# A state-space scan on one NeuronCore: step size transposed instead of its product with the input, and the scaled rows of the scan shared out anew among three engines

**Profiler page.** The page is one execution under the profiler, slowest core; times in us unless marked ns, Lnnn a source line. Parts: engine busy times, 40 slices in busy tenths (PEclk is TensorE's granted clock), DMA queues, the critical chain, the costliest instruction groups (busy, mean ns, idle before and its releaser), DMA issues. The chain is left out here.

```text
span 1338.2 us, 28802 instructions
## 1 busy us (share of the span) xinstructions
PE 1039.9 (78%) x9883; PEld 874.9 (65%) x9883; DVE 914.6 (68%) x1657; ACT 806.0 (60%) x1817; POOL 868.6 (65%) x822
## 2 busy tenths in 40 slices
PE   5877777777877748888888886037999999999970
PEld 3766565666666636666666664036998998999960
DVE  2889889888798837777777783783555555555434
ACT  4988797887978436666666663123455555554433
POOL 1999999989999836777777773314253473354333
PEclk8898899988889869999999995558999999999995
DMA  3222322223222110111111100104233444343227
GB/s 119 86 90 79 98 88 83 89 72 95 90 82 72 56 30 30 37 38 45 36 36 40 43 26 26 71 1 138 67 97 68 112 96 103 71 96 80 32 24 259
DMA packets 61795, 97.01 MB, mean 72 GB/s; under 512 B 10305, under 2 KB 36514, under 8 KB 59682
## 3 DMA queue, kind: packets, MB, share of 16 engines
q1 hardware_dynamic: 49442, 79.12, 18.2%
q0 software_dynamic: 12288, 17.05, 7.7%
HBM read 74.74 MB, written 21.40 MB: 72 GB/s over the span
## 5 line engine op out<-in xcount | busy, mean ns | idle before, releaser
L455 DVE TENSOR_TENSOR_SCAN scan_state<-scan_decay,scan_drive_ps 128x512 f32<-128x512 f32 x256 | 295.0, 1200 | 47.3 <-PE scan_drive_ps L281 35.3
L541 POOL TENSOR_TENSOR scan_hc<-scan_state,scan_c_sb 128x1024 f32<-128x1024 f32 x128 | 299.3, 2372 | 22.5 <-PE scan_drive_ps L281 16.4
L281 PE MATMUL scan_drive_ps<-all_ident,scan_scaled 128*128 128x128 f32 x1024 | 178.9, 303 | 102.0 <-DVE scan_state L455 59.8
L1595 POOL DMA_INDIRECT acc<-expert_rows,input_lst x64 | 111.3, 1739 | 182.0 <-DVE expert_rows L1724 167.3
L281 PEld LDWEIGHTS scan_drive_ps<-all_ident,scan_scaled 128*128 128x128 f32 x1024 | 126.3, 153 | 148.4 <-DVE scan_state L455 92.3
L1698 DVE TENSOR_TENSOR expert_hid_lo<-expert_hid,expert_hid_hi 128x512 fp32r<-128x512 f32 x128 | 88.6, 692 | 172.4 <-ACT expert_hid_hi L1682 172.4
L1677 ACT ACTIVATE expert_hid<-expert_h_ps,expert_b 128x512 f32<-128x512 f32 x128 | 88.1, 689 | 189.8 <-PE expert_h_ps L565 187.4
L376 ACT ACTIVATE scan_decay<-scan_delta,scan_a_neg 128x508 f32<-128x508 f32 x256 | 168.2, 710 | 12.8 <-DVE scan_state L455 12.8
L292 PE MATMUL scan_y_ps<-all_ident,scan_hc 128*128 128x128 f32 x1024 | 164.7, 288 | 2.6 <-POOL scan_hc L541 2.4
L386 ACT ACTIVATE scan_scaled<-scan_dxT,scan_bT 128x256 f32<-128x256 f32 x384 | 162.7, 498 | 0.0
L563 PE MATMUL expert_o_ps<-weights_w_hi,expert_hid_hi 128*128 128x256 f32 x512 | 143.3, 280 | 3.3 <-DVE expert_hid_lo L1698 3.3
(11 more groups left out here) (207 smaller groups left out, 2408.4 us busy)
## 6 DMA issues: line engine op xcount, KB each, us to landing
scan_c_sb<-rows SPq DMA_DIRECT2D x128, 256.0 KB, 3.1
weights_w<-w SPq DMA_DIRECT2D x16, 1024.0 KB, 4.9
table<-all_row SPq DMA_DIRECT2D x32, 132.0 KB, 1.8
scan_xT<-xT SPq DMA_DIRECT2D x8, 512.0 KB, 4.4
attn_ctxT<-ctxT SPq DMA_DIRECT2D x32, 128.0 KB, 2.5
acc<-all_row SPq DMA_DIRECT2D x32, 128.0 KB, 1.7
final_a<-acc SPq DMA_DIRECT2D x8, 512.0 KB, 7.4
out<-final_o SPq DMA_DIRECT2D x8, 512.0 KB, 4.1
```

Of the source, the lines that this page charges most:

```text
L281: last = pe.transpose(drive_ps[k][:, j * P:(j + 1) * P], scaled[:, p.slot, j, k * P:(k + 1) * P], ident[0][:])
L455: dve.tensor_tensor_scan(state[:, p.slot, k, :], decay[:, p.slot, k, :, :].rearrange("p b t -> p (b t)"), drive_ps[k][:], 0.0, ALU.mult, A ...
L541: pool.tensor_tensor(hc[:, p.slot, :, :], state[:, p.slot, :, :], c_sb[:, p.slot, :].unsqueeze(1).broadcast_to([P, KH, GT]), ALU.mult).the ...
L1595: pool.indirect_dma_start(out=acc_dram, out_offset=bass.IndirectOffsetOnAxis(ap=lst[h.parity][:, n:n + 1], axis=0), in_=rows[h.part][:, t, ...
```

**Old kernel.**

- median of three runs: 1335.4 us (1329.38 to 1335.6)
- profiled execution, its own time: 1339.98 us
- span of the profile: 1338.2 us
- busy, share of the span: TensorE / VectorE / ScalarE / GpSimd: 78% / 68% / 60% / 65%
- first and last start of the GpSimd product with C (line 541), 128 in all: 30.3 us and 464.6 us

**Reference program.**

```python
A = -jnp.exp(A_log)                                   # (256, 16)
x_dbl = jnp.einsum('bld,ed->ble', hidden_states, W_xproj)
dt_low, Bm, Cm = ...                                  # 64, 16 and 16 columns of x_dbl
delta = jax.nn.softplus(jnp.einsum('blr,dr->bld', dt_low, W_dt) + b_dt)
dA = jnp.exp(delta[..., None] * A)
dBx = (delta * x)[..., None] * Bm[:, :, None, :]
def step(h, inp):
    dA_t, dBx_t, C_t = inp
    h = dA_t * h + dBx_t
    y = jnp.einsum('bdn,bn->bd', h, C_t)
    return (h, y)
...
x = _layernorm(x + ys)
```

**Change tried.** The step size delta itself is transposed to token-major, in place of delta * x, and stays in PSUM until the next group's first two steps are scaled. The input x is loaded a second time, token-major (x_tok). VectorE makes delta * x from PSUM and x_tok (two instructions of 512 columns); ScalarE's two copies out of PSUM go. The scaled rows of steps 0 and 1 are made by VectorE, in one instruction for each sequence (delta from PSUM, times B, times x), those of steps 5, 9 and 13 by GpSimd, in one product of 1024 elements with B broadcast in place of four products of 256, and the other 11 by ScalarE as before. The shift of the layer norm goes from VectorE to GpSimd, as two small products, and ScalarE's inverse deviation comes one step earlier. The rest of the diff, left out, hands the token-major x to the function.

```diff
@@ -33,8 +33,9 @@
 RING = 4
 STEPS = NS
 LAG = 3
-POOL_STEPS = (3, 7, 11, 15)
-ACT_STEPS = tuple(n for n in range(STEPS) if n not in POOL_STEPS)
+POOL_STEPS = (5, 9, 13)
+DVE_STEPS = (0, 1)
+ACT_STEPS = tuple(n for n in range(STEPS) if n not in POOL_STEPS + DVE_STEPS)
 PROJ = R + 2 * NS
 
 
@@ -97,7 +98,7 @@
         return len(kind) * self.g + len([x for x in kind if x <= self.n])
 
 
-def scan_phase(nc, x1, ident, xT_dram, w_proj_dram, w_dt_dram, a_log_dram, c_dram, attention):
+def scan_phase(nc, x1, ident, xT_dram, x_dram, w_proj_dram, w_dt_dram, a_log_dram, c_dram, attention):
     with ExitStack() as ctx:
         s = Scope(nc, ctx, "scan")
         w_proj = s.sb("w_proj", [P, KH, PROJ])
@@ -111,7 +112,7 @@
         z_exp = s.sb("z_exp", [P, KH, GT])
         z_log = s.sb("z_log", [P, KH, GT])
         delta = [s.sb(f"delta{i}", [P, KH, GB, SEQ]) for i in range(2)]
-        dx = s.sb("dx", [P, KH, GT])
+        x_tok = [s.sb(f"x_tok{i}", [P, GB, D]) for i in range(2)]
         dxT = [s.sb(f"dxT{i}", [P, GB, D]) for i in range(2)]
         bT = [s.sb(f"bT{i}", [P, GB, NS]) for i in range(2)]
         scaled = s.sb("scaled", [P, RING, GB, D])
@@ -121,6 +122,8 @@
         hc = s.sb("hc", [P, RING, KH, GT])
         stats = s.sb("stats", [P, GB, 6])
         moment = s.sb("moment", [P, GB, 2])
+        mean_std = s.sb("mean_std", [P, GB])
+        zero = s.sb("zero", [P, GB])
         shift = s.sb("shift", [P, GB])
         ln_var = s.sb("ln_var", [P, GB])
         rstd = s.sb("rstd", [P, GB])
@@ -147,11 +150,12 @@
         z_exp_ready = s.sem("z_exp_ready")
         z_log_ready = s.sem("z_log_ready")
         delta_ready = s.sem("delta_ready")
-        dx_ready = s.sem("dx_ready")
-        dx_turned = s.sem("dx_turned")
+        x_tok_loaded = [s.sem(f"x_tok_loaded{i}") for i in range(2)]
+        delta_turned = s.sem("delta_turned")
         dxT_ready = s.sem("dxT_ready")
         scaled_by_act = s.sem("scaled_by_act")
         scaled_by_pool = s.sem("scaled_by_pool")
+        scaled_by_dve = s.sem("scaled_by_dve")
         decay_ready = s.sem("decay_ready")
         filled = s.sem("filled")
         scanned = s.sem("scanned")
@@ -164,6 +168,9 @@
         rstd_ready = s.sem("rstd_ready")
         shift_ready = s.sem("shift_ready")
         normed = s.sem("normed")
+        mean_std_ready = s.sem("mean_std_ready")
+        mean_std_seen = s.sem("mean_std_seen")
+        rstd_seen = s.sem("rstd_seen")
         stats_seen = s.sem("stats_seen")
         proj_seen = s.sem("proj_seen")
         filled_seen = s.sem("filled_seen")
@@ -196,9 +203,10 @@
 
                 def load_x(grp):
                     sp.wait_ge(y_started, 2 * (grp.g - 1))
-                    sp.wait_ge(dx_ready, grp.g - 1)
+                    sp.wait_ge(scaled_by_dve, len(DVE_STEPS) * (grp.g - 1))
                     sp.sem_inc(x_free, 1)
                     sp.dma_start(xT[grp.par][:], xT_dram[:, :, ds(grp.g * GT, GT)]).then_inc(x_loaded[grp.par], 16)
+                    sp.dma_start(x_tok[grp.par][:], x_dram[:, ds(grp.g * GB, GB), :]).then_inc(x_tok_loaded[grp.par], 16)
 
                 def group(grp):
                     for n in range(STEPS):
@@ -215,7 +223,9 @@
                 sp.dma_start(ident[0][:], ident[1]).then_inc(const_loaded, 16)
                 sp.dma_start(w_dt[:], w_dt_dram).then_inc(const_loaded, 16)
                 sp.dma_start(a_log[:], a_log_dram).then_inc(const_loaded, 16)
+                sp.dma_start(x_tok[0][:], x_dram[:, 0:GB, :]).then_inc(x_tok_loaded[0], 16)
                 sp.dma_start(xT[1][:], xT_dram[:, :, GT:2 * GT]).then_inc(x_loaded[1], 16)
+                sp.dma_start(x_tok[1][:], x_dram[:, GB:2 * GB, :]).then_inc(x_tok_loaded[1], 16)
                 store_c(Group(0, 0))
                 for n in range(RING - 1):
                     load_c(Group(0, 0).at(n))
@@ -228,6 +238,7 @@
                     if part == 0 and k == 0:
                         pe.wait_ge(x_loaded[grp.par], 16 * (grp.pair + 1))
                         since(pe, dxT_ready, 2 * grp.g)
+                        since(pe, scaled_by_dve, len(DVE_STEPS) * grp.g)
                     c = slice(part * GT // 2, (part + 1) * GT // 2)
                     last = pe.matmul(m_ps[0][0:PROJ, c], w_proj[:, k, :], xT[grp.par][:, k, c], start=(k == 0), stop=(k == KH - 1),
                                      skip_group_check=True)
@@ -249,14 +260,14 @@
                     if part == 1:
                         last.then_inc(z_ready, 1)
 
-                def turn_dx(grp, half):
-                    pe.wait_ge(dx_ready, grp.g + 1)
+                def turn_delta(grp, half):
+                    pe.wait_ge(delta_ready, KH * (grp.g + 1))
                     for j in range(2):
                         for k in range(KH):
                             c = j * D + k * P
                             b = 2 * half + j
-                            last = pe.transpose(m_ps[half][:, c:c + P], dx[:, k, b * P:(b + 1) * P], ident[0][:])
-                    last.then_inc(dx_turned, 1)
+                            last = pe.transpose(m_ps[half][:, c:c + P], delta[grp.par][:, k, b, :], ident[0][:])
+                    last.then_inc(delta_turned, 1)
 
                 def start_y(grp, half):
 
@@ -274,6 +285,8 @@
                     if k == 0:
                         if p.n in POOL_STEPS:
                             pe.wait_ge(scaled_by_pool, p.through(POOL_STEPS))
+                        elif p.n in DVE_STEPS:
+                            pe.wait_ge(scaled_by_dve, p.through(DVE_STEPS))
                         else:
                             pe.wait_ge(scaled_by_act, p.through(ACT_STEPS))
                     since(pe, scanned, KH * (p.q - 1) + k + 1)
@@ -307,7 +320,7 @@
                     if n == 10:
                         start_y(grp, half)
                     if n == 12:
-                        turn_dx(grp, half)
+                        turn_delta(grp, half)
 
                 def group(grp):
                     for n in range(STEPS):
@@ -363,11 +376,6 @@
                     since(act, delta_ready, KH * grp.g)
                     act.activation(z_log[:], z_exp[:], ACT.Ln, bias=1.0).then_inc(z_log_ready, 1)
 
-                def copy_dx(grp, half):
-                    act.wait_ge(dx_turned, 2 * grp.g + half + 1)
-                    act.activation(dxT[grp.par][:, 2 * half:2 * half + 2, :].rearrange("p j d -> p (j d)"), m_ps[half][:],
-                                   ACT.Copy).then_inc(dxT_ready, 1)
-
                 def decays(p):
                     if p.n == 0:
                         act.wait_ge(delta_ready, KH * (p.g + 1))
@@ -412,9 +420,6 @@
                         softplus_exp(grp)
                     if n == 10:
                         softplus_log(grp)
-                    if n == 13:
-                        copy_dx(grp, 0)
-                        copy_dx(grp, 1)
 
                 def group(grp):
                     for n in range(STEPS):
@@ -424,7 +429,7 @@
                             if ahead.n in ACT_STEPS:
                                 scale_dx(ahead)
                         if grp.at(n - STEPS) is not None:
-                            if n == 6:
+                            if n == 5:
                                 inv_std(grp.minus_one())
                             if n == 7:
                                 normalise(grp.minus_one())
@@ -461,10 +466,25 @@
                     dve.scalar_tensor_tensor(delta[grp.par][:, k, :, :].rearrange("p b t -> p (b t)"), m_ps[k][:], 0.0, z_log[:, k, :],
                                              ALU.max, ALU.add).then_inc(delta_ready, 1)
 
-                def step_inputs(grp):
-                    dve.wait_ge(delta_ready, KH * (grp.g + 1))
-                    since(dve, dx_turned, 2 * grp.g)
-                    dve.tensor_tensor(dx[:], delta[grp.par][:].rearrange("p k b t -> p k (b t)"), xT[grp.par][:], ALU.mult).then_inc(dx_ready, 1)
+                def step_inputs(grp, half):
+
+                    dve.wait_ge(delta_turned, 2 * grp.g + half + 1)
+                    if half == 0:
+                        dve.wait_ge(x_tok_loaded[grp.par], 16 * (grp.pair + 1))
+                        since(dve, scaled_by_pool, len(POOL_STEPS) * (grp.g - 1))
+                        since(dve, scaled_by_act, len(ACT_STEPS) * (grp.g - 1))
+                    dve.tensor_tensor(dxT[grp.par][:, 2 * half:2 * half + 2, :].rearrange("p j d -> p (j d)"), m_ps[half][:],
+                                      x_tok[grp.par][:, 2 * half:2 * half + 2, :].rearrange("p j d -> p (j d)"), ALU.mult).then_inc(dxT_ready, 1)
+
+                def scale_dx(p):
+
+                    if p.n == DVE_STEPS[0]:
+                        dve.wait_ge(b_copied, p.g + 1)
+                    since(dve, filled, KH * (p.q - RING + 1))
+                    for j in range(GB):
+                        last = dve.scalar_tensor_tensor(scaled[:, p.slot, j, :], m_ps[j // 2][:, (j % 2) * D:(j % 2 + 1) * D],
```

(34 more changed lines are left out.)

**Predicted.** The prediction took GpSimd to bound the scan at 54.6 us a group; with three engines then at 45 to 46 us plus 3 us, 49 us a group, it saved 8 x (54.6 - 49) = 45 us: 1290 us, 8 in 10 between 1268 and 1315.

**Effect.** New time over old: 0.9665, so faster.

The changed kernel takes 1287.5 us (median of four runs, 1284.7 to 1290.6) where the kernel before takes 1332.4: a ratio of 0.9665, 95% interval 0.962 to 0.971. The profiled execution's span is 1283.0 us against 1338.2. That is 55 us, where the medians differ by 45: the profiled execution of the kernel before, at 1339.98 us, lay 7.6 us above its median. The products with C (line 563 now) start between 28.6 and 411.3 us, and the last takes 2.4 us, so that a group takes (411.3 + 2.4 - 28.6) / 8 = 48.1 us instead of 54.6. From the start of the last product to the end it is 871.7 us, before it was 1338.2 - 464.6 = 873.6: the gain lies in the scan.

A forecast was written before the change was run, and what follows sets the result against it.

The forecast's parts named there:

- GpSimd as the pace of the scan: In the scan GpSimd, some 96% busy, sets the pace: its 54 us of products match the 54.6 us a group takes.
- The price of the broadcast product: On GpSimd, three products of 1024 elements at 2.37 us each replace 16 us of quarter-products, leaving GpSimd 45.5 us a group.
- The stalled shift: Layer norm's shift on VectorE ran 6.27 us, TensorE then idling 5.10 us; moving it removes a stall overlapping GpSimd's limit, not added.
- Three engines at 45 to 46 us, and 3 us for their overlap: In the changed scan GpSimd, VectorE and ScalarE, coupled by rings of four, overlap imperfectly: 49 us a group.
- VectorE's new instructions: In each scan group VectorE gains eight instructions of 256 columns and two of 512 from PSUM, about 4.4 us.
- The allowance of 3 us: Added to each scan group because three engines at 45 to 46 us won't overlap perfectly.
- ScalarE's work comes in a bunch: In a scan group ScalarE keeps near 46 us of work, bunched in steps 7 to 10.
- VectorE as the next pace: Once GpSimd's load falls the other engines matter; VectorE comes to near 44 to 46 us a scan group.
- VectorE's new instructions might wait as the shift did: Strongest way to slower: ten waits of 2.37 us beside GpSimd, VectorE's group 68 us, kernel about 1440 us; slower overall 0.06.
- The phases behind the scan only start earlier.: After the scan, later phases only start earlier, beside 45 us saved in the scan.

**Why the prediction was right, and what in it was not.**

The prediction was 1290 us, 49 us a group of the scan; measured were 1287.5 us and 48.1. The main cause is the one it named, GpSimd's load: with the four quarter-products of a scaled step replaced by one broadcast product, and nothing else, the kernel took 1277.0 us where it had taken 1333.8, and with the quarter-products put back into the changed kernel it took 1298.5 instead of 1287.5. That the number came so close is partly luck, as the terms of the sum show.

**GpSimd as the pace of the scan.** The prediction argued this from GpSimd's 96% of busy time and 54 us of work in a group of 54.6; a run shows it. With only VectorE's instruction for the layer norm's shift made free of its wait (the kernel then took 1318.2 us), GpSimd was busy 269.45 of 270 us and a group took 52.2 us. So GpSimd's work was 52 us and not 54, a sum of mean lengths whose records overlap, and in the kernel before it stood dry for the other 2.4.

**The price of the broadcast product.** The prediction put it at 2.37 us, that of the product with C, which has the same size; it measured 1.92. GpSimd came to 42.1 us a group (236.58 of 270 us, of 48.1), not 45.5.

**The stalled shift isn't added to the gain.** The shift, a 128x4 instruction, ran 6.27 us on VectorE, and the prediction took that to overlap GpSimd's limit. Right. Moved alone to GpSimd it saved 10 us, no more than the 2.4 us a group that GpSimd had stood dry (19 us in eight groups), and put back on VectorE in the changed kernel it costs nothing (1285.8 us). Its 6.27 us went with GpSimd's load: with the broadcast product alone the shift fell to about 1.5 us in most groups, though nothing in it was changed.

**Three engines at 45 to 46 us, and 3 us for their overlap.** The sum of 49 came out near, but its terms did not. VectorE, ScalarE and GpSimd have 42 us of work each. One reason is again the overlapping records: eleven recurrences in a row took 12.32 us, 1.12 each, and their mean is 1.20. VectorE's new instructions were priced about right (by the 0.69 us for 512 columns they come to 4.1 us a group, not the 4.4 stated; measured were 4.6). The allowance of 3 us was too small: VectorE waits 5.5 us a group, 31.1 us of 270, in the pieces between the recurrences. The two errors nearly cancelled. Of the 31.1 us, 19.4 are for a logarithm that ScalarE reaches late; the prediction had seen that ScalarE's work comes in a bunch. What it didn't see is the load of x: TensorE waits 6.8 of the 270 us for it, and VectorE's 9.3 us for the last sum of the group before stand right behind these waits in the trace; no run loads x earlier.

**VectorE as the next pace.** Two runs bear this out: with one scaled step moved from VectorE to GpSimd the changed kernel took 1276.4 us, and with pieces moved between steps, so that VectorE waits less, 1274.0. But both together took 1276.0, so VectorE isn't the only limit; TensorE's wait for x grew there to 11.3 of 270 us.

**VectorE's new instructions might wait as the shift did.** This was the prediction's way to a slower kernel, priced at 1440 us; it didn't happen. Four take 1.63 us. Like the step-size instruction that the prediction held against it, they read one of their tensors from PSUM.

**What it did not see.** The prediction counted the transposed step size and VectorE's scaled rows as part of a balanced whole; together they cost. The kernel before with the two GpSimd parts alone (broadcast product and shift) took 1273.3 us, 14 us less than the whole change. One step moved off VectorE gave back 11 of these, so most of the loss is VectorE's share, on the engine that had become the slowest. The transposed route (delta turned in place of delta * x, x loaded twice) isn't what costs in the scan: without VectorE's steps the scan was the shortest of all, 361.1 us from first to last product against 382.7.

**"The phases behind the scan only start earlier."** True of this change (871.7 us behind the last product's start, 873.6 before), not of every faster scan: with no step on VectorE the kernel took 1279.7 and 1283.8 us all the same. In one profile of it 17.7 us were given back behind the scan, 13.4 of them in the attention stage, at a granted clock of 0.94 instead of 1.00.

**What to carry to other kernels.**

When one engine is busy 95% of a stage, price the change on that engine first, and then look at who comes next, with its in-order waits and not its busy time alone: here three engines stood at 88%, and VectorE's 5.5 us of waits a group were part of the limit. Moving work from the saturated engine to the next one can undo part of what a cheaper instruction gained; try the cheaper instruction alone. A long wait of a small instruction may be only the visible end of another engine's backlog: count what that engine idles behind it, not the wait. And where an engine waits for another, follow that one back as well: VectorE's wait for TensorE began in part with TensorE's own wait for a load.

**What the runs showed of the hardware.**

A VectorE instruction of 128x4 with both tensors in SBUF took 6.2 us (median) beside a busy GpSimd and 0.16 us at the end of the scan, with GpSimd idle. With one tensor operand, and the other factor as a scalar for each partition, four instructions of one column took 0.55 us beside the same GpSimd. It is the operands that matter here, not the operation: the step-size instruction, of the same kind as the shift but with one tensor in PSUM, took 0.69 us for 512 columns, while the product dx, of another kind but with both tensors in SBUF, stretched from 1.9 us to as much as 5.1. The Trainium skill, "SBUF — State Buffer", section "Who interferes with whom", says that a VectorE instruction with two SBUF inputs contends with a GpSimd instruction that reads SBUF and that one with at most one SBUF input, outside VectorE's two-port modes, doesn't; the runs agree (6.2 against 0.55 us). It also has the second to issue wait until the first has finished. In the cases shown here the wait ends with a GpSimd product, but not always the first: with the broadcast product alone a wait of 1.46 us ended at the first, and before the change one of 6.27 us went past two such ends, up to the third. What decides at which end it gets in wasn't tried.

One two-operand product of 1024 elements on GpSimd takes 1.92 us, and four one-operand products of 256 take 3.6 in most cases, up to 4.7. The product with C, also 1024 elements and two operands, takes 2.37; the difference between the two stays open.

The lower clock in the attention stage came in a kernel that keeps TensorE busier in the scan ahead of it than the others, 232.23 of 270 us at a granted clock of 0.96, against 218.57 at 0.94 in the changed kernel. 1.00 is the level of 2.4 GHz; a mean of 0.94 holds spells of 1.2 GHz. But the first profile of the same kernel had 230.99 us of 270 in the scan and 1.00 in the attention stage from 453 to 693 us, so a busy scan alone doesn't bring it. Its cause stays open.
